# Attention maxima and scores on the 32-row strip of one head

**Trace summary.** How to read it: one execution, slowest core, us unless ns; L and a number is a source line. 1 busy time by engine, 2 the same in 40 slices (tenths; PEclk the granted TensorE clock), 3 DMA queues, 4 the chain that set the end, 5 groups by cost and what they waited for, 6 DMA issues and landing times.

```text
span 172.3 us, 3591 instructions; the slowest of 8 cores (170.4 to 172.3 us)
## 1 busy us (share of the span) xinstructions
PE 163.9 (95%) x1172; PEld 128.7 (75%) x1172; DVE 138.5 (80%) x407; ACT 99.6 (58%) x210; POOL 77.2 (45%) x98
## 2 busy tenths in 40 slices
PE   7999998999999999999999988999999999999980
PEld 6865676455645556546779987998899999999960
DVE  2366879887779789877548898879997999989984
ACT  2168757875576658787797746484544334343420
POOL 8365798998959997667000342200120380000000
PEclk9999889999999999999999999999999999999998
DMA  5899995000000000000000000000000000000100
GB/s 113 227 329 306 319 326 212 0 6 0 4 0 0 0 4 0 0 4 0 2 4 0 2 0 4 0 0 0 4 2 0 0 4 0 0 8 0 34 0 30
DMA packets 4320, 8.37 MB, mean 49 GB/s; under 512 B 823, under 2 KB 3406, under 8 KB 3918
## 3 DMA queue, kind: packets, MB, share of 16 engines
q1 hardware_dynamic: 3742, 7.89, 14.8%
q10 hardware_dynamic: 560, 0.25, 0.5%
HBM read 7.88 MB, written 0.26 MB: 47 GB/s over the span
## 4 chain that ended last, share of the span: by engine, by line
PE 79%; DVE 13%; issue 3%; POOL 2%; ACT 0%; DVEq 0%; POOLq 0%
PE bank L510 10%; PE bank L522 9%; PE bank L492 9%; PE bank L734 7%; PE bank L620 4%; PE bank L453 4%; PE bank L458 4%; PE bank L719 4%; PE bank L721 4%; PE bank L720 4%; PE bank L462 3%; PE bank L469 3%; DVE acc L1172 2%; DVE acc L1318 2%; POOL rstd L1420 2%
## 5 line engine op out<-in xcount | busy, mean ns | idle before, releaser
L1053 DVE TENSOR_REDUCE nm<-bank 128x1 f32<-128x512 f32 x64 | 42.0, 686 | 8.3 <-PE bank L492 8.1
L844 ACT ACTIVATE probs<-bank 128x512 f32<-128x512 f32 x44 | 25.1, 598 | 10.4 <-PE bank L510 10.3
L939 ACT ACTIVATE gel<-bank,vec 128x256 f32<-128x256 f32 x34 | 16.2, 475 | 25.4 <-PE bank L721 24.6
L510 PE MATMUL bank<-qx,ks 128*128 128x512 f32 x64 | 29.6, 475 | 0.0
L492 PE MATMUL bank<-ks,qm 128*128 128x512 f32 x64 | 28.9, 462 | 0.5 <-DVE nm L1053 0.5
L1418 POOL TENSOR_SCALAR rstd<-mv 128x2 f32<-128x2 f32 x6 | 1.4, 232 | 40.4 <-DVE mv L1029 40.4
L734 PE MATMUL bank<-fc,a 128*128 128x128 f32 x120 | 18.6, 278 | 0.8 <-DVE acc L1318 0.5
L1318 DVE SCALAR_TENSOR_TENSOR acc<-bank,comb_all,acc 128x128 f32<-128x128 f32 x60 | 18.1, 343 | 0.3 <-PE bank L734 0.2
L620 PE MATMUL bank<-w,hz 128*128 128x128 f32 x128 | 17.2, 279 | 0.3 <-ACT hz L897 0.3
L1300 DVE SCALAR_TENSOR_TENSOR a<-bank,vec,gel 128x256 f32<-128x256 f32 x34 | 16.3, 479 | 1.4 <-issue 1.2
L492 PEld LDWEIGHTS bank<-ks,qm 128*128 128x128 f32 x64 | 12.4, 194 | 6.5 <-DVE nm L1053 1.9
(11 more groups left out here) (244 smaller groups left out, 390.9 us busy)
## 6 DMA issues: line engine op xcount, KB each, us to landing
w<-in_w SPq DMA_DIRECT2D x2, 1024.0 KB, 10.0
fc<-in_fc SPq DMA_DIRECT2D x1, 1920.0 KB, 16.4
fc<-in_fc SPq DMA_DIRECT2D x1, 960.0 KB, 18.9
rows<-in_rows SPq DMA_DIRECT2D x1, 512.0 KB
w_dt<-in_w_dt SPq DMA_DIRECT2D x1, 256.0 KB, 4.7
sfc<-in_sfc SPq DMA_DIRECT2D x1, 256.0 KB, 10.4
out<-x_all SPq DMA_DIRECT2D x2, 128.0 KB, 2.0
w_in<-in_w_in SPq DMA_DIRECT2D x1, 192.0 KB, 4.4
```

What stands on the lines that cost most here:

```text
L510: pe.matmul(ps_t[j % 2][:], ks[:, g, kt * P:(kt + 1) * P], qx[:, n % 2, 2 * rp:2 * rp + 2, :], start=True, stop=True).then_inc(t_made, 1)
L844: a.activation(prob(j), ps_t[j % 2][:], ACT.Exp, scale=SCALE).then_inc(exp_done, 1)
L939: a.activation(gel[:, k % RING, :], ps_g[k % RING][:, 0:SH], ACT.Gelu, bias=bias).then_inc(gelu_done, 1)
L1053: v.tensor_reduce(nm[:, n % 2, t, r:r + 1], ps_m[i % 2][:], AX, ALU.max, negate=True).then_inc(s_read, 1)
```

**Starting point.**

- time, median of 3 runs: 172.93 us
- profiled execution: span of its slowest core (core 0): 172.3 us
- span of the 8 cores: 170.4 to 172.3 us
- TensorE matmul busy: 163.9 us (95%), 1172 matmuls
- TensorE weight load busy: 128.7 us (75%)
- VectorE busy: 138.5 us (80%)
- ScalarE busy: 99.6 us (58%)
- GpSimd busy: 77.2 us (45%)
- chain that ended last: TensorE 79%, VectorE 13%, GpSimd 2%

**Reference program.**

```python
q, k, v = (heads(q), heads(k), heads(v))            # 16 heads, 8 channels each
scores = jnp.einsum('bhqd,bhkd->bhqk', q, k) / jnp.sqrt(jnp.asarray(hd, x.dtype))
attn = jax.nn.softmax(scores, axis=-1)
o = jnp.einsum('bhqk,bhkd->bhqd', attn, v)
```

**Patch.** The maxima matmul reads the queries' own 32-row strip of head r, and the keys' same strip, instead of a masked copy on 128 rows. A score item was one key tile of two heads in one matmul of 512 columns; it is now two key tiles of one head in two matmuls of 256 columns, on the head's strip. The order of items changes with it: four consecutive score items are the four heads of one pair of key tiles, so the weighted sum of a key tile waits for four exponentials. GpSimd's masked copies (L1450, L1457, L1480) and VectorE's first one (L1350) are gone with their semaphores; scores wait for VectorE's shifted queries directly.

```diff
--- before.py
+++ after.py
@@ -481,14 +481,14 @@
                     if g:
                         pe.wait_ge(gb.read, gb.full(f"q{g}"))
                     else:
+                        pe.wait_ge(gb.read, gb.full("xT_1"))
                         pe.wait_ge(first_read, 2)
+                if i == ITEMS * NG:
+                    pe.wait_ge(gb.read, gb.full("q0"))
                 if i >= 2:
                     pe.wait_ge(s_read, i - 1)
-                if i == 0:
-                    pe.wait_ge(first_qm, 1)
-                elif n or r:
-                    pe.wait_ge(qm_made, H1 - 1 + n if n else r)
-                q, k = qm[:, n % 2, r, t * P:(t + 1) * P], ks[:, g, :]
+                strip = slice(32 * r, 32 * r + 32)
+                q, k = qs[strip, g, SH * h + t * P:SH * h + (t + 1) * P], ks[strip, g, :]
                 pe.matmul(ps_m[i % 2][:], q, k, start=True, stop=True).then_inc(s_made, 1)
 
             def shift(n):
@@ -499,28 +499,32 @@
 
             def scores(j):
 
-                n, kt, rp = j // ITEMS, j % ITEMS // 2, j % 2
-                g = n % NG
-                if j % ITEMS < 2:
-                    pe.wait_ge(qx_made, 2 * n + rp + 1)
+                n, m, r = j // ITEMS, j % ITEMS // 4, j % 4
+                h, g = n // NG, n % NG
+                if j % ITEMS == 0:
+                    pe.wait_ge(gc.read, gc.full(f"shift{n}"))
                 if j == 0:
                     pe.wait_ge(u_read, 2)
                 if j >= 2:
                     pe.wait_ge(exp_done, j - 1)
-                pe.matmul(ps_t[j % 2][:], ks[:, g, kt * P:(kt + 1) * P], qx[:, n % 2, 2 * rp:2 * rp + 2, :],
-                          start=True, stop=True).then_inc(t_made, 1)
+                strip = slice(32 * r, 32 * r + 32)
+                for c in range(2):
+                    kt = 2 * m + c
+                    mm = pe.matmul(ps_t[j % 2][:, SH * c:SH * (c + 1)], ks[strip, g, kt * P:(kt + 1) * P],
+                                   qs[strip, g, SH * h:SH * (h + 1)], start=True, stop=True)
+                mm.then_inc(t_made, 1)
 
             def weighted(n, kt):
 
                 g = n % NG
-                pe.wait_ge(exp_done, ITEMS * n + 2 * kt + 2)
+                pe.wait_ge(exp_done, ITEMS * n + 4 * (kt // 2) + 4)
                 if n == 0 and kt == 0:
                     pe.wait_ge(v_read, 1)
                 if n >= 1 and kt == 0:
                     pe.wait_ge(ot_made, n)
                 for r in range(4):
                     mm = pe.matmul(ps_o[32 * r:32 * r + 32, 0:SH], v_aug[:, kt, 4 * g + r, :],
-                                   prob(ITEMS * n + 2 * kt + r // 2)[:, r % 2 * SH:(r % 2 + 1) * SH], start=(kt == 0), stop=(kt == T - 1))
+                                   prob(ITEMS * n + 4 * (kt // 2) + r)[:, kt % 2 * SH:(kt % 2 + 1) * SH], start=(kt == 0), stop=(kt == T - 1))
                 mm.then_inc(pv_done, 1)
 
             def ssm_at(s):
@@ -840,7 +844,7 @@
                 n = j // ITEMS
                 act.wait_ge(t_made, j + 1)
                 if j >= PROBS:
-                    act.wait_ge(pv_done, (j - PROBS) // 2 + 1)
+                    act.wait_ge(pv_done, 2 * ((j - PROBS) // 4) + 2)
                 a.activation(prob(j), ps_t[j % 2][:], ACT.Exp, scale=SCALE).then_inc(exp_done, 1)
 
             def ssm_at(s):
@@ -1346,8 +1350,6 @@
             dve.wait_ge(w_vec, 16)
             dve.wait_ge(first_hi, 1)
             first(qs, "bq", ps_m[0], 1, 0).then_inc(first_read, 1)
-            dve.wait_ge(first_read, 1)
-            v.tensor_scalar(qm[:, 0, 0, :], qs[:, 0, 0:SH].bitcast(F32), wide("strip1", H1)[:, 0:1], None, ALU.mult).then_inc(first_qm, 1)
             dve.wait_ge(first_hi, 2)
             first(ks, "bk", ps_a, 0, 0).then_inc(ga.read, 1)
             dve.wait_ge(first_hi, 3)
@@ -1439,23 +1441,6 @@
                                 ALU.pow).then_inc(pre[h].sem, 1)
             pool.wait_ge(w_vec, 16)
             p.tensor_copy(bv_wide[:], col("bv").broadcast_to([P, P])).then_inc(consts.sem, 1)
-            def heads(n):
-
-                h, g = n // NG, n % NG
-                if n < NG:
-                    pool.wait_ge(gb.read, gb.full(f"q{g}"))
-                if n >= 2:
-                    pool.wait_ge(s_made, ITEMS * (n - 1))
-                q = qs[:, g, SH * h:SH * (h + 1)].bitcast(F32).unsqueeze(1).broadcast_to([P, 4, SH])
-                p.tensor_tensor(qm[:, n % 2], q, wide("strip1", H1).unsqueeze(2).broadcast_to([P, 4, SH]),
-                                ALU.mult).then_inc(qm_made, 1)
-
-            def first_head(r):
-
-                if r == 1:
-                    pool.wait_ge(first_read, 1)
-                p.tensor_scalar(qm[:, 0, r, :], qs[:, 0, 0:SH].bitcast(F32), wide("strip1", H1)[:, r:r + 1], None, ALU.mult).then_inc(qm_made, 1)
-
             def shift_pieces(n):
 
                 pool.wait_ge(s_read, ITEMS * (n + 1))
@@ -1468,18 +1453,6 @@
                 pool.wait_ge(pieces, 2 * n + 1)
                 p.tensor_tensor(at[:, :, :, KS + 1], nm[:, n % 2], at[:, :, :, KS], ALU.subtract).then_inc(pieces, 1)
 
-            def shifted(n):
-
-                h, g = n // NG, n % NG
-                pool.wait_ge(gc.read, gc.full(f"shift{n}"))
-                if n >= 2:
-                    pool.wait_ge(t_made, ITEMS * (n - 1))
-                q = qs[:, g, SH * h:SH * (h + 1)].bitcast(F32).unsqueeze(1).broadcast_to([P, 2, SH])
-                for rp in range(2):
-                    one = vec[:, V["strip1"] + 2 * rp:V["strip1"] + 2 * rp + 2]
-                    p.tensor_tensor(qx[:, n % 2, 2 * rp:2 * rp + 2, :], q, one.unsqueeze(2).broadcast_to([P, 2, SH]),
-                                    ALU.mult).then_inc(qx_made, 1)
-
             def scale_down(lo, hi):
 
                 p.tensor_tensor(fc2[:, lo:hi], fc2[:, lo:hi], vec[:, V["mult"] + lo:V["mult"] + hi].unsqueeze(2).broadcast_to([P, hi - lo, P]),
@@ -1535,16 +1508,9 @@
                     stack_rest(2, ga, "k1", ks)
                 if s == POOL_AT["rest_q1"]:
                     stack_rest(3, gb, "q1", qs)
-                if s == POOL_AT["heads0"]:
-                    for r in range(1, H1):
-                        first_head(r)
                 for n in range(NI):
-                    if n and s == POOL_AT[f"heads{n}"]:
-                        heads(n)
                     if s == POOL_AT[f"pieces{n}"]:
                         shift_pieces(n)
-                    if s == POOL_AT[f"shifted{n}"]:
-                        shifted(n)
                 for k in range(6):
                     if s == POOL_AT[f"conv{k}"]:
                         conv_sum(k)
```

**Forecast.** TensorE was taken to set the pace from 30 to 80 us. Gains of 4.8 us from strip overlap and 0.5 us at the start, less 0.4 us of waiting, gave 172.9 - 4.9 = 168.0 us, range 164.8 to 171.6.

**After the run.** Change in run time: +15.0%.

| | before | changed |
|---|---|---|
| time | 172.89 us (172.84 to 173.01, 4 runs) | 199.03 us (198.19 to 199.28 in three runs, a fourth 222.92) |
| ratio | | 1.150, 95% interval 1.147 to 1.154 |
| span of the slowest core | 172.3 us | 197.0 us (cores 185.0 to 197.0) |
| mean granted clock by core | 0.983 to 0.999 | 0.861 to 0.940 |
| TensorE busy, GpSimd busy | 163.9 us, 77.2 us | 187.2 us, 45.4 us |

The account below looks back on a forecast made before the run.

Parts of the forecast that it names:

- TensorE sets the pace from 30 to 80 us: Where maxima and scores run side by side: TensorE busy throughout each stretch, VectorE in 76 to 92% of it.
- A score item of two 256-column matmuls costs as much as one of 512: Score matmuls: two of 256 columns at 0.11 to 0.12 us each, so an item stays near 0.24 us.
- Neighbouring strips overlap, so one of the two 0.23 us disappears: Maxima beside the next score on neighbouring row strips: step 1.0 to 0.90 us, 4.8 us saved over 48 shared steps.
- The first weighted sums wait for four exponentials, 0.4 us: First weighted sums: the new order makes them wait for four exponentials, a loss of 0.4 us.
- The column strips show what row strips do: Weighted sums on four column strips take 58 ns each while one lasts 386 ns; row strips expected to overlap likewise.
- The way to the other side: Strongest slower case: no row-strip overlap, costlier scores, full 0.6 us wait, slightly lower clock; 174.5 us, chance of slower 0.11.
- Less work on GpSimd gives 0.5 us at the start: Kernel start: removing GpSimd's masks worth a few tenths; the sum took about 0.5 us gained at the start.

**Why the prediction was wrong.**

I predicted 168.0 us (164.8 to 171.6) and the kernel took 199.03 us. The main cause is the granted TensorE clock. Matmuls that read 32 rows of the array made it fall to its lower level, 1.2 GHz, in one or two stretches of 20 to 27 us on every core, while the engine was busy. With masked copies and everything else kept, 128 rows gave 173.5 us at a clock of 0.99, 64 rows 180.9 us at 0.99 (in a second run two of eight cores fell to 0.94), and 32 rows spans up to 196.6 us at 0.87 to 0.93. Of the 25 us between the spans of 171.7 us (128 rows, new order) and 197.0 us (changed), 18 to 20 us are the clock and 5 to 7.5 us the changes between few and all rows, the overlap taken off. The bounds come from two stand-ins for the changed kernel at full clock: the 64-row kernel's span of 179.2 us, and an estimate of 177 us.

So two terms failed. The forecast sum had nothing for the granted clock, and nothing for going from 128 rows to 32 and back.

Point by point:

- **TensorE sets the pace from 30 to 80 us.** Right, and still true after: on a core at full clock VectorE waited 13.2 us for maxima matmuls where it had waited 7.1. (VectorE's lowest share before was 77%, not 76.)
- **A score item of two 256-column matmuls costs as much as one of 512.** Right: with the new order on 128 rows the two took 0.23 us, and the whole kernel 0.6 us more than before.
- **Neighbouring strips overlap, so one of the two 0.23 us disappears and the step falls from 1.0 to 0.90 us, 4.8 us in all.** The overlap is real, and where two steps are adjacent it is even as large as that: with all heads on one strip two steps took 1.14 us, on neighbouring strips 0.67. But 0.20 us of each figure is the change from 128 rows to 32, so that only 0.27 us is saved against the 0.94 us of the kernel before, and a step that stands alone between other matmuls saves nothing. The sum had no term for that change. A projection behind a strip took 1.06 instead of 0.86 us, a maxima matmul alone between projections 0.43 instead of 0.23 us. On a core at full clock the first 32 maxima took 4.6 us longer and the last 32, where scores run beside them, as long as before (32.3 against 32.1 us). So this step failed without the clock too: at full clock the kernel was 4.9 us behind by the last of the maxima.
- **The first weighted sums wait for four exponentials, 0.4 us.** About right for the order alone, which cost 0.6 us in all with 128 rows. With strips three exponentials, 1.8 us, stood in the chain of that core by the end of the maxima, which the sum did not have; what part the new order has in that stays open.
- **The column strips show what row strips do.** The weighted sums on column strips ran four at a time at full clock. The overlap carried over, the clock did not. A column strip uses all 128 rows, a row strip a quarter of them; that this is the difference is not shown by itself, but fits the series of 128, 64 and 32 rows.
- **The way to the other side: no overlap, and the clock falls a little at the start, 174.5 us.** The clock was named but priced at next to nothing: 64 times 0.02 us and 0.6 us on top of 172.9 already make 174.8, or 174.3 with the gain of 0.5 us at the start. It fell by half, not at the start but from about 30 us on in seven of the eight cores, and for 20 to 27 us at a time.
- **Less work on GpSimd gives 0.5 us at the start.** Not seen: the first reduction starts at 11.3 us in both kernels (core 0 of the changed one, core 5 of the one before), and GpSimd's busy time fell from 77.2 to 45.4 us without use.

What lowers the clock is not a gap and not idleness. The kernel before with 64 tiny 32-row matmuls put in was 22 us slower at a clock of 0.99, and with every head on one strip, where TensorE is busy in every slice, the clock fell furthest (0.74 to 0.87). The Trainium skill, TensorE: Matmul & The Clock Gate, Part 1, ties the half clock to how busy the engine has been. Here the engine's busy share was 97% and more at half clock, and the rows in use decided. The two go together only if the rows count in what is called busy, which no run shows directly. When it happens stays open: some cores had one such stretch and some two, and from 60 to 77 us all eight had the full clock while the strip matmuls ran on.

The Trainium skill, TensorE: Matmul & The Clock Gate, section on packing small matmuls, gives a speedup of 3.07 for four 32-row matmuls side by side. The pairs here went 1.14 / 0.67 = 1.7 times as fast as on one strip, and 0.94 / 0.67 = 1.4 times as fast as on 128 rows, where two steps were adjacent.

**What to carry to other kernels.**

Before moving a stream of matmuls onto a part of the array's rows, count how much of TensorE's work stays on all rows, and look at the granted clock first in the trace of the trial: strips of 32 rows can halve the clock while the engine reads fully busy, and every matmul in such a stretch pays, those on 128 rows too. Count too how often the stream alternates with matmuls of 128 rows, since each change cost about 0.2 us here, which shows as no wait. Strips on different rows gained time here only where they were adjacent; whether a long run of them would pay, with the clock as it was, no run shows. A masked operand on all rows can be the faster way even though three quarters of its products are zero.

**What the runs showed of the hardware.**

- With maxima and scores on 64 rows the clock stayed at 0.992 to 0.996 on all eight cores in one run and on six of eight in another; on 32 rows no core had more than 0.941 in any of seven runs. With the maxima alone on 32 rows 13 cores of 24 kept it.
- Two steps on neighbouring strips of rows took 0.67 us, on one strip 1.14 us, at full clock.
- A matmul of 32 rows and 32 columns between 128-row matmuls cost 0.21 us of its own and 0.20 us on the next matmul, at full clock.
- A half-clock stretch cost 0.37 us for each of its microseconds, an estimate from the spans of two cores of the changed kernel. Why it is less than half is not shown.
